# Attention loop: GpSimd's combine and products wait for VectorE's compares of the slot instead of its last mask

**Trace summary.** The page is one execution under the profiler, slowest core; times in us unless marked ns, Lnnn a source line. Parts: engine busy times, 40 slices in busy tenths (PEclk is TensorE's granted clock), DMA queues, the critical chain, the costliest instruction groups (busy, mean ns, idle before and its releaser), DMA issues.

```text
span 1035.2 us, 27169 instructions
## 1 busy us (share of the span) xinstructions
PE 992.7 (96%) x11243; PEld 881.7 (85%) x11243; DVE 793.9 (77%) x1175; ACT 664.1 (64%) x995; POOL 263.8 (25%) x312
## 2 busy tenths in 40 slices
PE   7998899999999999998988999999999989999998
PEld 6877899999999999997767888888888877778887
DVE  6789999999999999964986333457766579866554
ACT  3479999999898989714775343344455556655431
POOL 3112233344433343453431000000263000006500
PEclk9999999999999999999999999999999999999999
DMA  9931111111111111803763000110163124453242
GB/s 245 107 66 41 63 44 43 63 44 43 44 45 62 43 43 44 271 22 110 234 221 135 1 1 1 23 60 1 51 213 103 56 92 129 125 179 89 91 129 101
DMA packets 53600, 89.99 MB, mean 87 GB/s; under 512 B 5904, under 2 KB 30096, under 8 KB 52976
## 3 DMA queue, kind: packets, MB, share of 16 engines
q1 hardware_dynamic: 43104, 67.26, 19.6%
q0 software_dynamic: 7296, 12.59, 6.8%
q10 hardware_dynamic: 3088, 8.49, 2.6%
HBM read 74.82 MB, written 26.08 MB: 97 GB/s over the span
## 4 chain that ended last, share of the span: by engine, by line
PE 43%; DVE 4%; DMA 2%; ACT 2%; issue 1%; POOL 1%; SPq 0%; DVEq 0%; ACTq 0%; POOLq 0%
PE bank L1365 17%; PE bank L1832 16%; PE bank L1909 2%; DMA xs<-sorted_latent_rows 2%; PE bank L691 1%; PE bank L1860 1%; PE bank L1861 1%; PE bank L1863 1%; PE bank L1817 1%; DMA xr<-in_x 1%; PE bank L1815 1%; DVE hid L1156 1%; DVE hid L1159 1%; PE bank L1853 1%; PE bank L1814 1%
## 5 line engine op out<-in xcount | busy, mean ns | idle before, releaser
L753 ACT ACTIVATE arena<-arena 128x1024 fp8e4<-128x1024 f32 x320 | 336.9, 1135 | 2.4 <-ACT arena L745 1.4
L1007 PE MATMUL bank<-arena 128*128 128x132 f16 x4096 | 283.5, 220 | 12.1 <-DVE arena L853 6.4
L1007 PEld LDWEIGHTS bank<-arena 128*128 128x128 fp8e4 x4096 | 244.4, 97 | 13.9 <-DVE arena L853 7.4
L1365 PE MATMUL bank<-xt,up_parts 128*128 128x512 f32 x768 | 187.9, 394 | 2.1 <-DVE up_parts L1349 2.1
L1832 PE MATMUL bank<-down_parts,h_parts 128*128 128x512 f32 x768 | 184.5, 389 | 0.0
L1011 PE MATMUL bank<-arena 128*128 128x66 f16 x4096 | 172.4, 195 | 0.0
L1365 PEld LDWEIGHTS bank<-xt,up_parts 128*128 128x128 f32 x768 | 143.4, 189 | 31.4 <-issue 2.1
L1832 PEld LDWEIGHTS bank<-down_parts,h_parts 128*128 128x128 f32 x768 | 143.9, 188 | 30.0 <-issue 0.2
L824 DVE TENSOR_SCALAR arena<-arena 128x1024 uint8<-128x1024 f32 x192 | 169.3, 948 | 0.0
L1011 PEld LDWEIGHTS bank<-arena 128*128 128x128 fp8e4 x4096 | 153.5, 98 | 0.0
L1339 DVE TENSOR_TENSOR relu_sb<-relu_sb 128x512 f32<-128x512 f32 x64 | 44.3, 692 | 119.9 <-ACT relu_sb L1314 119.8
(11 more groups left out here) (244 smaller groups left out, 1381.2 us busy)
## 6 DMA issues: line engine op xcount, KB each, us to landing
arena<-s_rows SPq DMA_DIRECT2D x32, 512.0 KB, 3.7
sorted_latent_rows<-zeros SPq DMA_DIRECT2D x1, 4992.0 KB, 18.2
xs<-sorted_latent_rows SPq DMA_DIRECT2D x39, 128.0 KB, 2.1
sorted_expert_rows<-expert_y SPq DMA_DIRECT2D x39, 128.0 KB, 1.7
arena<-in_adjT POOLq DMA_DIRECT2D x8, 512.0 KB, 27.1
xr<-in_x SPq DMA_DIRECT2D x16, 256.0 KB, 4.7
x_rows<-hid SPq DMA_DIRECT2D x16, 256.0 KB, 4.2
up_sb<-in_upT ACTq DMA_DIRECT2D x4, 1024.0 KB, 5.5
```

The costliest lines, as they stand in the source:

```text
L753: last = nc.scalar.activation(m8[:, k, j, :], s1b[:, k % 2, :], ACT.Sigmoid, bias=bias_now[:, k % 2, j:j + 1], scale=STEEP, saturate=False)
L1007: last = nc.tensor.matmul(o, m8[:, k, j, i * P:(i + 1) * P], vs[:, b, j, :], start=(j == 0), stop=(j == T - 1))
L1365: last = nc.tensor.matmul(bank[6 + s % 2][:, :], sa[:, s % 2, a, k, :], xt[c][:, b, k, :], start=(i == 0), stop=(i == len(mm) - 1))
```

**Starting point.**

- time, median of 3: 1034.56 us (1034.47 to 1037.38)
- profiled execution: time, span: 1036.99 us, 1035.2 us
- busy over the span: PE, DVE, ACT, POOL: 96%, 77%, 64%, 25%
- VectorE compares, L824: 192 of 948 ns
- VectorE first mask, L832: 32 of 1779 ns
- VectorE second mask, L839: 32 of 2818 ns
- GpSimd idle before the combine, L949: 213.3 us, 194.3 of it ended by L839

**Task.**

```python
x = layernorm(x)
seq = (x @ W_seq).reshape(N, H, DH)               # N 2048, H 16, DH 32
scores = score1[:, :, None] + score2[:, None, :]  # seq . a1, seq . a2
scores = leaky_relu(scores, 0.2) + (1 - adj) * -65500
attn = softmax(scores, axis=-1)
hidden = einsum('hij,jhd->ihd', attn, seq)
...
```

**Patch.** The two waits ahead of a slot of GpSimd become one: VectorE's compares of its slot `u - 1` (those for unit `u + 3`), which stand ahead of the two masks. `combine` itself still waits for the collected sums, and `products` for the low part that frees their buffer.

```diff
                 def body(p, first):
                     for k in range(4):
-                        pool.wait_ge(m_ready, 4 * p + k + 3)
-                        pool.wait_ge(unit_in_psum, 4 * p + k + 1)
+                        pool.wait_ge(dve_compared, 4 * p + k + 4)
                         if k or not first:
                             combine(p - (k == 0), (k - 1) % 4)
                         if k % 2 == 0:
```

**After the run.** The edit hardly moved the run time (-0.29%).

| | before | after |
|---|---|---|
| time, median of 20 runs each | 1036.59 us | 1033.53 us |
| ratio, with its 95% interval | | 0.9971 (0.9961 to 0.9982) |
| profiled execution's span | 1035.2 us | 1032.0 us |
| POOL busy | 263.8 us | 358.7 us |
| compares L824, 192, mean | 948 ns | 879 ns |

The change made the kernel 0.3% faster, 3.1 us by the medians (1.9 to 4.0 us by the interval). The forecast was 1044 us, a slowdown: the direction was missed.

What follows compares the result with a forecast made beforehand. VectorE was taken to bound the attention loop, just ahead of TensorE. The mask's wait of about 0.5 us less 0.15 us given back costs 0.35 us a slot; over 27 slots, 1034.6 + 9.5 = 1044 us, range 1029 to 1050.

Steps and rivals of the forecast that it cites:

- VectorE sets the pace, by a little: Attention loop: VectorE busy 59.83 of 60 us, TensorE 59.20; time off VectorE counts only for some 6 us over the loop.
- The masks and GpSimd hinder each other: Beside the two masks: a two-input VectorE operation and a GpSimd operation slow each other, as add (0.85 to 1.44 us) and subtraction.
- the first multiply goes ahead of the second mask: GpSimd's combine: its first multiply waits for the first mask, then slips in; the second mask waits about 0.5 us.
- the second multiply waits for the mask: GpSimd's combine: its second multiply is held until the second mask of 2.82 us ends.
- The products still lie on the compares: GpSimd's products after the combine: ending only some 0.7 us earlier, they still fall on VectorE's next compares.
- About 0.15 us of a slot is given back on the compares: VectorE's compares: about 0.15 us given back, so each slot costs 0.35 us net, 9.5 us over 27 slots.
- its fast end: Masks and GpSimd run side by side, compares regain 1.5 us per pair, TensorE alone bounds: 1028.5 us; faster given 0.26.
- GpSimd was expected to end 0.7 us earlier: GpSimd's work in a slot, started beside the masks: it ends only some 0.7 us earlier than before.

**Why the forecast of a slowdown was wrong.**

VectorE goes through a slot for each unit: it collects sums out of PSUM, in two of four slots subtracts to get the low part of the values, makes six compares, and masks in two steps. The cause of the gain: GpSimd's combine (two multiplies and an add in each slot) used to end 2.75 us after VectorE's second mask, on VectorE's compares, and each multiply or add that meets a compare lengthens it. Started beside the masks, the combine ends 1.36 us after the second mask and no longer meets the compares. VectorE, which sets the pace of the attention loop, gets back 2.08 us of compares for a pair of heads (four slots) and about 0.2 us of the subtraction beside them, and pays 4 x 0.44 = 1.76 us on the second mask; a pair takes 46.59 us for 47.03. Over six pairs in the middle of the loop VectorE took 279.58 us (431.55 - 151.97) for 282.33 (433.67 - 151.34), 2.75 us less. The whole loop, up to the last collect, which waits for TensorE, was 2.08 us shorter in the profiled executions. The medians differ by 3.1 us, ratio 0.9971 (0.9961 to 0.9982), that is 1.9 to 4.0 us, which holds both figures.

Point by point:

- *VectorE sets the pace, by a little: time taken off it counts only until TensorE's gaps are used up.* It held. VectorE is busy 59.83 of the 60 us from 340 to 400 us before and after, and what was taken off it shortened the loop. TensorE's gaps from 160 to 400 us fell from 4.02 to 0.74 us, and 0.80 us of VectorE's lead was gone at the last collect. In its stretch from 100 to 160 us TensorE was granted 0.94 of full clock in this execution, for 0.97 before, so not all of that loss need come from the change.
- *The masks and GpSimd hinder each other; the first multiply goes ahead of the second mask, which waits about 0.5 us, and the second multiply waits for the mask.* It held: the second mask took 3.26 us for 2.82, and the second multiply 3.21 us for 0.64. With GpSimd released by the first mask instead, so that the second is already running when GpSimd asks, that mask was 2.82 us again, the pair took 46.39 us, and the ratio to the kernel before was 0.9965 (0.9949 to 0.9980).
- *The products still lie on the compares.* It held: GpSimd's two big multiplies of the products cost each of the two slots that have them 1.64 us of compares in both kernels.
- *About 0.15 us of a slot is given back on the compares, so that the mask's 0.5 us outweighs it.* This is the term that failed. It measured 0.71, 0.58, 0.40 and 0.39 us in the four slots, 0.52 on average, and about 0.05 more a slot on the subtraction. Half a microsecond paid less 0.15 made a loss of 0.35 us a slot; 0.44 paid less 0.57 is a gain of 0.13 (0.11 by the length of the pair). The range given, 1029 to 1050 us, covers the measured time, but by luck: its fast end stood for masks and GpSimd running side by side, and the second masks of a pair lost 1.76 us.

Two things hid in that term. The 4.63 us of six compares without products was set beside 6.39 us with them as if GpSimd cost those compares nothing, but the combine's add and the end of its multiply were in it; six compares with GpSimd quite idle take 4.05 us, which the first compares of the loop showed in the kernel before too, where GpSimd has nothing to do:

```profile
70.28 4.06 DVE L824 TENSOR_SCALAR arena<-arena 128x1024 uint8<-128x1024 f32 x6
```

And GpSimd was expected to end 0.7 us earlier, where it ended 1.39 us earlier: both its multiplies are done 0.49 us after the mask's end, where before they only began 0.46 us after it and were done at 1.70, and its add, away from the compares, takes 0.66 us for 0.85.

That it was the compares and no other effect of the early start was shown by halves, in the rows more than in the times. With the early start only in the two slots in which the compares follow the collect at once, the pair took 46.67 us, most of the gain (ratio 0.9985, 0.9970 to 0.9999); with it only in the two slots in which the subtraction stands between, 46.96 us, and no difference in time (1.0006, 0.9989 to 1.0022). Dropping the wait for TensorE alone, with the wait for the last mask kept, gave 46.83 us for a pair by starting the combine 0.06 and 0.14 us sooner in two of the four slots, and a time that cannot be told from before (0.9991, 0.9978 to 1.0005). So by the rows 0.20 of the pair's 0.44 us could be had by that alone, and the early start adds the other 0.24.

The Trainium skill, page "SBUF — State Buffer", section "Who interferes with whom", states that a VectorE instruction with two SBUF inputs contends with a GpSimd instruction that reads SBUF, and that issue order decides which of the two is blocked. The traces agree: asked during the first mask, the multiply went ahead and the second mask lost 0.44 us; asked during the second mask, the multiply waited 2.2 us (2.83 less 0.64) and the mask lost nothing. The same section states that VectorE's `tensor_reduce` never contends with GpSimd on trn2. The traces agree: the collect, with GpSimd beside it in every one of these kernels, took 1.37 to 1.38 us in the middle of the loop, and 1.38 us early in the loop before, with GpSimd idle.

**What to carry to other kernels.**

When GpSimd's work has to run beside a full VectorE, price each pair of operations that can meet, and price it against a row in which GpSimd is truly idle, not against the mildest row of the loop. The same work costs nothing beside a reduction out of PSUM (1.38 us with and without it), 0.3 to 0.8 us an operation beside a compare, and beside a two-input operation it is either held itself or holds the next one; where it starts decides which. A release in the middle of such a two-input operation that is followed by the reduction is the cheapest found here by the rows: 46.39 us for a pair, against 46.59 with the release by the compares, though the kernel's times do not tell the two apart (0.9965, 0.9949 to 0.9980, and 0.9971, 0.9961 to 0.9982).

**What the runs showed that was not expected.**

Six compares that ought to last 4.05 us lost 1.64 us to two GpSimd multiplies booked with 1.57 us each: each multiply costs one compare 0.82 us, and the compares between are undisturbed (0.74 us). The 1.57 us probably hold waiting too: behind the loop, with VectorE idle, a GpSimd multiply of the same shape takes 1.05 us.

```profile
460.86 1.05 POOL L665 TENSOR_TENSOR hn<-hid,rden 128x512 f32<-128x512 f32 x1
```

Leaving out one wait in front of GpSimd's combine let it start 0.06 us sooner after the mask in one slot of four and 0.14 us in another, which was worth 0.2 us for a pair (47.03 to 46.83 us), although the trace puts GpSimd's idle time before the combine down to the mask and not to TensorE.
